# A transformer layer with linear attention and a ternary feed-forward: first V and K tiles slab by slab, last ring slots tile by tile

## The edit

At the start, the identity gets a semaphore of its own and is loaded first, so ScalarE splits the first slab of V before it waits for the small parameters. The first tile is normalised after slab 0 and not after slab 3; the second tile after slab 8 and not after slab 11, and its load is issued at m = 6 and not at m = 8. `project_first` runs the three products slab by slab, each as its slab is split, for V and then for K of tile 0. The bias of V is loaded after slab 11, that of K after slab 15, both formerly after slab 5. The small product for `vfb` moves from bank 2 at the very start to bank 6 before the first K. At the end, the last stage's last four ring entries are no longer worked entry by entry with all four tiles in each: TensorE waits for all four slots and then runs tile 0 through all 16 chunks, then tile 1, and so on, and counts each tile in `y_tile`, on which `pj_half` waits.

```diff
--- before.py
+++ after.py
@@ -218,7 +218,7 @@
             return Hb[:, i * 1024 + hl * 512:i * 1024 + hl * 512 + 512]
 
 
-        par_in, x_in, bias_in = sem("par_in"), sem("x_in"), sem("bias_in")
+        id_in, par_in, x_in, bias_in = sem("id_in"), sem("par_in"), sem("x_in"), sem("bias_in")
         pw_in = [sem(f"pw_in{j}") for j in range(4)]
         pw_hi, pw_split = sem("pw_hi"), sem("pw_split")
         ws_in = [sem("ws_in0"), sem("ws_in1")]
@@ -257,7 +257,7 @@
         l_xb, l_v1, l_rs1, l_x1, l_v2, l_rs2, l_z, l_zh, l_zl = (
             sem("l_xb"), sem("l_v1"), sem("l_rs1"), sem("l_x1"), sem("l_v2"), sem("l_rs2"),
             sem("l_z"), sem("l_zh"), sem("l_zl"))
-        t2_mm, t2_ok = sem("t2_mm"), sem("t2_ok")
+        t2_mm, t2_ok, y_tile = sem("t2_mm"), sem("t2_ok"), sem("y_tile")
         dve_own, act_own, pool_own = sem("dve_own"), sem("act_own"), sem("pool_own")
 
         def wait_slab_out(eng, o):
@@ -323,12 +323,12 @@
                 w = wv_d if m < ND else wk_d
                 sy.dma_start(out=PST[m % 4], in_=w[(m % ND) * 128:(m % ND + 1) * 128, :]
                              ).then_inc(pw_in[m % 4], 16)
-                if m == 5:
-                    sy.dma_start(out=BV, in_=row("bv")).then_inc(bias_in, 16)
-                    sy.dma_start(out=BK, in_=row("bk")).then_inc(bias_in, 16)
-                if m == 8:
+                if m == 6:
                     sy.wait_ge(z_lo, 1)
                     load_x(1)
+                if m == 11:
+                    sy.dma_start(out=BV, in_=row("bv")).then_inc(bias_in, 16)
+            sy.dma_start(out=BK, in_=row("bk")).then_inc(bias_in, 16)
             sy.wait_ge(pw_split, 2 * ND)
             load_slab(0)
             load_slab(1)
@@ -535,29 +535,40 @@
                                    start=False, stop=(s == NT - 1), skip_group_check=True)
                 ins.then_inc(kv_mm, 1)
 
-
-            t.wait_ge(par_in, 16 * 5)
-            for c in range(ND):
-                ins = t.matmul(bank(2)[:, c * 16:(c + 1) * 16], Eb[0:16, c * 128:(c + 1) * 128],
-                               fbt[:], start=True, stop=True)
-            ins.then_inc(vfb_mm, 1)
+            def project_first(b, wh, wl, m0, done):
+
+                for k in range(ND):
+                    t.wait_ge(pw_split, m0 + k + 1)
+                    for j in range(2):
+                        cols = slice(j * 512, (j + 1) * 512)
+                        for pi, (l, w) in enumerate(((0, wh), (1, wh), (0, wl))):
+                            ins = t.matmul(bank(b + j), T4[:, l, k, 0:128], wslab(w, k)[:, cols],
+                                           start=(pi == 0 and k == 0),
+                                           stop=(pi == 2 and k == ND - 1))
+                        if k == ND - 1:
+                            ins.then_inc(done, 1)
+
             t.wait_ge(idb_ok, 1)
             t.wait_ge(z_hi, 1)
             t.wait_ge(z_lo, 1)
             transposes(0, both(ZHL))
 
-            t.wait_ge(pw_split, ND)
-            t.wait_ge(consts, 1)
-            for b in (6, 7):
-                t.matmul(bank(b), zeros_b[:], wv_h[:, 0:512], start=True, stop=False,
-                         skip_group_check=True)
             for s in range(NT):
                 t.wait_ge(te_hi, s + 1)
                 t.wait_ge(te_lo, s + 1)
-                for j in range(2):
-                    if s:
+                if s == 0:
+                    project_first(0, wv_h, wv_l, 0, v_mm)
+                else:
+                    for j in range(2):
                         t.wait_ge(v_ev, 2 * (s - 1) + j + 1)
-                    project(s, j, j, wv_h, wv_l).then_inc(v_mm, 1)
+                        project(s, j, j, wv_h, wv_l).then_inc(v_mm, 1)
+                if s == 1:
+
+                    t.wait_ge(vfb_ok, 1)
+                    t.wait_ge(consts, 1)
+                    for b in (6, 7):
+                        t.matmul(bank(b), zeros_b[:], wv_h[:, 0:512], start=True, stop=False,
+                                 skip_group_check=True)
                 if s:
                     kv_product(s - 1)
                 if s + 1 < NT:
@@ -565,12 +576,18 @@
                     t.wait_ge(z_lo, s + 2)
                     transposes(s + 1, both(ZHL))
                 if s == 0:
-                    t.wait_ge(pw_split, 2 * ND)
-                    t.wait_ge(vfb_ok, 1)
-                for j in range(2):
-                    if s:
+
+                    t.wait_ge(par_in, 16 * 4)
+                    for c in range(ND):
+                        ins = t.matmul(bank(6)[:, c * 16:(c + 1) * 16],
+                                       Eb[0:16, c * 128:(c + 1) * 128], fbt[:],
+                                       start=True, stop=True)
+                    ins.then_inc(vfb_mm, 1)
+                    project_first(2, wk_h, wk_l, ND, kq_mm)
+                else:
+                    for j in range(2):
                         t.wait_ge(kq_ev, 2 * (s - 1) + j + 1)
-                    project(s, 2 + j, j, wk_h, wk_l).then_inc(kq_mm, 1)
+                        project(s, 2 + j, j, wk_h, wk_l).then_inc(kq_mm, 1)
 
             t.wait_ge(ws_split, WQ_LAST + 1)
             for s in range(NT):
@@ -619,6 +636,8 @@
             for k, (kind, g, h, ns) in enumerate(STAGES):
                 base, other = 4 * (k % 2), 4 * ((k + 1) % 2)
                 gcols = slice(g * GS, (g + 1) * GS)
+                if k == len(STAGES) - 1:
+                    ns -= NR
                 for i in range(ns):
                     n = RING0[k] + i
                     slot = RINGb[n % NR]
@@ -767,6 +786,20 @@
                                                stop=(l == 1 and c == ND - 1))
                         ins.then_inc(t2_mm, 1)
 
+            n0 = RING0[-1] - NR
+            for n in range(n0, n0 + NR):
+                t.wait_ge(ring_in[n % NR], 16 * (n // NR + 1))
+            for tt in range(4):
+                tk = slice(tt * 128, (tt + 1) * 128)
+                for i in range(4 * NR):
+                    hi_i = NF - 4 * NR + i
+                    wh = RINGb[(n0 + i // 4) % NR][:, (i % 4) * 512:(i % 4 + 1) * 512]
+                    b = 4 * ((len(STAGES) - 1) % 2) + tt
+                    t.matmul(bank(b), h_pair(hi_i, 0)[:, tk], wh, start=False, stop=False)
+                    ins = t.matmul(bank(b), h_pair(hi_i, 1)[:, tk], wh, start=False,
+                                   stop=(hi_i == NF - 1))
+                ins.then_inc(y_tile, 1)
+
 
         def prog_act(a):
             st = Steps(a, act_own)
@@ -809,25 +842,25 @@
                         slab_hi(n)
 
 
+            a.dma_start(out=ident[:], in_=ident_d).then_inc(id_in, 16)
             a.dma_start(out=Eb[0:16, :], in_=vw_d).then_inc(par_in, 16)
             a.dma_start(out=fbt[:], in_=fbt_d).then_inc(par_in, 16)
-            a.dma_start(out=ident[:], in_=ident_d).then_inc(par_in, 16)
             a.dma_start(out=b1c[:], in_=b1_d).then_inc(par_in, 16)
             a.dma_start(out=gate_c, in_=gate_d.partition_broadcast(128)).then_inc(par_in, 16)
-            a.wait_ge(par_in, 16 * 5)
+            p_hi(0)
+            a.wait_ge(id_in, 16)
             a.copy(ident_b[:], ident[:]).then_inc(idb_ok, 1)
-            for m in range(4):
-                p_hi(m)
             z_affine(0)
-            for m in range(4, ND):
+            for m in range(1, 4):
                 p_hi(m)
             t_lo(0, 0)
-            for m in range(ND, ND + 4):
+            for m in range(4, ND + 1):
                 p_hi(m)
             z_affine(1)
-            for m in range(ND + 4, 2 * ND):
+            for m in range(ND + 1, 2 * ND):
                 p_hi(m)
             a.wait_ge(consts, 1)
+            a.wait_ge(par_in, 16 * 4)
 
 
             for s in range(NT):
@@ -1036,21 +1069,21 @@
             v.memset(half_pow, -0.5)
             v.memset(negone, -1.0).then_inc(consts, 1)
             z_stats(0)
-            for m in range(4):
+            p_lo(0)
+            z_low(0)
+            for m in range(1, 4):
                 p_lo(m)
-            z_low(0)
+            t_hi(0, 0)
             for m in range(4, ND):
                 p_lo(m)
-            t_hi(0, 0)
-            for m in range(ND, ND + 4):
-                p_lo(m)
             z_stats(1)
+            p_lo(ND)
             z_low(1)
-            for m in range(ND + 4, 2 * ND):
+            for m in range(ND + 1, 2 * ND):
                 p_lo(m)
             v.wait_ge(vfb_mm, 1)
             vf3 = vfb[:].rearrange("p (c r) -> p c r", r=32)
-            ps3 = bank(2)[:, 0:128].rearrange("p (c r) -> p c r", r=16)
+            ps3 = bank(6)[:, 0:128].rearrange("p (c r) -> p c r", r=16)
             st.after(v.tensor_copy(vf3[:, :, 0:16], ps3))
             v.tensor_tensor(vf3[:, :, 16:32], ps3, vf3[:, :, 0:16], ALU.subtract
                             ).then_inc(vfb_ok, 1)
@@ -1212,7 +1245,10 @@
 
                 kind, g, h, ns = STAGES[k]
                 q = HALF0[k] + t
```

(5 more changed lines are left out.)

## The program it belongs to

```python
q, k, v = (heads(Wq, bq), heads(Wk, bk), heads(Wv, bv))      # heads: x @ W + b, 16 heads of 64
eq, ek = jax.nn.elu(q), jax.nn.elu(k)
qn = eq / jnp.linalg.norm(eq, axis=-1, keepdims=True)
kn = ek / jnp.linalg.norm(ek, axis=-1, keepdims=True)
kv = jnp.einsum('bhsd,bhse->bhde', kn, v)
ctx = jnp.einsum('bhsd,bhde->bhse', qn, kv) / jnp.float32(math.sqrt(HD))
attn_out = _layernorm(ctx @ Wo + bo + x, g1, be1)
h = _gelu(attn_out @ W1 + b1)
out = _layernorm(h @ W2 + b2 + attn_out, g2, be2)
...
def _bitlinear(x, w_latent):                # weights rounded to -1, 0, 1, times a scale per row
...
h = _bitlinear(x, w_fc) + gate * (x @ v.T @ fast_b.T @ u.T)
r = jnp.maximum(h, 0.0)
return _bitlinear(r * r, w_proj)
...
x = x + _L0_attn_ref(_layernorm(x), ...)    # x is (8, 2048, 1024), FF = 4096
x = x + _L0_ffn_ref(_layernorm(x), ...)
```

## Where the time went without the edit

| what | value |
|---|---|
| time, median of 3 runs | 3316.18 us (3315.51 to 3736.1) |
| the profiled execution's own time | 3307.78 us |
| its span, slowest core (7) | 3306.3 us (cores: 3295.4 to 3306.3) |
| TensorE busy with matmuls | 3096.0 us (94%) |
| VectorE busy | 1239.6 us (37%) |
| ScalarE busy | 738.9 us (22%) |
| GpSimd busy | 352.6 us (11%) |
| granted TensorE clock, core 7 | 0.977 |
| chain that ended last: TensorE, VectorE, DMA, issue | 74%, 7%, 6%, 5% |

### One profiled run, no edit

How to read it: one execution, slowest core, us unless ns; L and a number is a source line. 1 busy time by engine, 2 the same in 40 slices (tenths; PEclk the granted TensorE clock), 3 DMA queues, 4 the chain that set the end, 5 groups by cost and what they waited for, 6 DMA issues and landing times.

```text
span 3306.3 us, 41114 instructions; the slowest of 8 cores (3295.4 to 3306.3 us)
## 1 busy us (share of the span) xinstructions
PE 3096.0 (94%) x15378; PEld 1469.5 (44%) x15378; DVE 1239.6 (37%) x1773; ACT 738.9 (22%) x1039; POOL 352.6 (11%) x308
## 2 busy tenths in 40 slices
PE   5878998995889999999999999999999999999998
PEld 2444454442434444444444444444444444444443
DVE  4434444655986644441035022003412200440311
ACT  3222323652335521111013001002300100220310
POOL 0010111223550000110011000001100000100000
PEclk9888999997999999999999999999999999999999
DMA  5323326556457678643334333333323333332322
GB/s 180 108 84 109 102 83 186 159 178 112 166 178 238 237 217 243 180 140 106 115 104 126 99 118 102 102 120 111 114 93 124 102 102 121 110 103 89 105 89 82
DMA packets 187825, 433.01 MB, mean 131 GB/s; under 512 B 59232, under 2 KB 75744, under 8 KB 187632
## 3 DMA queue, kind: packets, MB, share of 16 engines
q1 hardware_dynamic: 172544, 379.91, 37.1%
q0 software_dynamic: 14592, 50.34, 4.7%
q10 hardware_dynamic: 496, 0.15, 0.0%
HBM read 353.78 MB, written 76.55 MB: 130 GB/s over the span
## 4 chain that ended last, share of the span: by engine, by line
PE 74%; DVE 7%; DMA 6%; issue 5%; POOL 4%; ACT 4%; SPq 0%; DVEq 0%; ACTq 0%; POOLq 0%
PE ps L648 20%; PE ps L655 13%; PE ps L702 7%; PE ps L703 7%; PE ps L697 7%; PE ps L698 7%; PE ps L699 7%; PE ps L524 3%; POOL col L1347 3%; DMA R<-wpj 2%; PE ps L533 1%; DMA R<-wq 1%; DVE R L1029 1%; DVE col L1024 1%; DMA a_res<-R 1%
## 5 line engine op out<-in xcount | busy, mean ns | idle before, releaser
L648 PE MATMUL ps<-T,R 128*128 128x512 bf16 x3072 | 672.1, 380 | 1.2 <-ACT R L926 1.2
L524 PE MATMUL ps<-H,T 128*128 128x512 bf16 x2304 | 511.1, 383 | 4.9 <-DVE vfb L1055 4.0
L655 PE MATMUL ps<-T,R 128*128 128x512 bf16 x2048 | 462.9, 379 | 0.0
L648 PEld LDWEIGHTS ps<-T,R 128*128 128x128 bf16 x3072 | 299.8, 98 | 357.5 <-issue 5.1
L697 PE MATMUL ps<-R,H 128*128 128x512 bf16 x1024 | 388.1, 379 | 2.4 <-ACT R L926 1.5
L702 PE MATMUL ps<-R,H 128*128 128x512 bf16 x1024 | 388.1, 379 | 0.0
L698 PE MATMUL ps<-R,H 128*128 128x512 bf16 x1024 | 388.1, 379 | 0.0
L699 PE MATMUL ps<-R,H 128*128 128x512 bf16 x1024 | 388.1, 379 | 0.0
L703 PE MATMUL ps<-R,H 128*128 128x512 bf16 x1024 | 388.1, 379 | 0.0
L524 PEld LDWEIGHTS ps<-H,T 128*128 128x128 bf16 x2304 | 226.0, 99 | 276.5 <-issue 17.9
L1328 DVE CAST H<-R 128x512 bf16<-128x512 f32 x256 | 123.9, 484 | 540.9 <-ACT R L940 344.1
(11 more groups left out here) (135 smaller groups left out, 2417.3 us busy)
## 6 DMA issues: line engine op xcount, KB each, us to landing
R<-w1s SPq DMA_DIRECT2D x128, 512.0 KB, 3.4
R<-w2s SPq DMA_DIRECT2D x128, 512.0 KB, 3.3
R<-fcs SPq DMA_DIRECT2D x128, 288.0 KB, 2.8
R<-pjs SPq DMA_DIRECT2D x64, 512.0 KB, 3.3
R<-x SPq DMA_DIRECT2D x32, 512.0 KB, 5.4
R<-w1t SPq DMA_DIRECT2D x32, 512.0 KB, 5.5
w1s<-R SPq DMA_DIRECT2D x32, 512.0 KB, 4.4
R<-w SPq DMA_DIRECT2D x32, 512.0 KB, 5.6
```

Of the source, the lines that this page charges most:

```text
L524: ins = t.matmul(bank(b), T4[:, l, k, ts], wslab(w, k)[:, cols], start=(pi == 0 and k == 0), stop=(pi == 2 and k == ND - 1))
L648: ins = t.matmul(bank(b), slot[:, o:o + 128], T4[:, l, c, gcols], start=(pi == 0 and c == 0), stop=(pi == 2 and c == ND - 1))
L655: t.matmul(bank(b), slot[:, c * 128:(c + 1) * 128], T4[:, l, c, gcols], start=(l == 0 and c == 0), stop=False)
```

## Forecast, written ahead of the run

TensorE was taken to bound the middle, left alone, with gains at two ends where it waits: 9.5 us (start) + 4.0 us (end) = 13.5 us, so 3316.2 - 13.5 = 3302.7 us; predicted 3302.5 us, range 3292 to 3313.

## Timing with the edit

New time over old: 0.9959, so close to no change.

The changed kernel takes 3302.73 us (median of seven) beside 3314.94 us for the kernel before on the same chip; the ratio is 0.9959 with a 95% interval of [0.9948, 0.9971], so 0.4% faster, about 13.6 us and clear of noise. In some executions of every kernel the cores of one die run long at a lower granted clock (here 3788.49 and 3416.3 us after, 3736.1 us before), and the ratios and comparisons leave those executions, or those cores of them, out. The profiled execution took 3299.79 us, its slowest core (6) spans 3297.5 us, the others 3283.3 to 3296.4 us.

What follows compares the result with a forecast made beforehand.

Steps and rivals of the forecast that it cites:

- The start's gain is what the last split moves: Start: the gain equals the shift of the last weight slab's split, not how early V or K of tile 0 finish.
- a chain through VectorE and DMA: Loop over the tiles, after the start: it was said to run as a chain through VectorE and DMA; no size given.
- V and K of tile 0 slab by slab: Start: how early V or K of tile 0 are done was said not to set the gain; no size given.
- The size of the start: Start: last split near 46.5 us instead of 55.9 us, 9.5 us gained (5 to 14).
- The first split: Start, ScalarE: splitting of the first weight slab should begin about 6 us earlier.
- half of the 4.3 us: Start, ScalarE: half of the 4.3 us idle wait for the statistics of tile 1 should go.
- The three tiles finished under TensorE's work: End: with three tiles finished under TensorE's work, the last store follows at the first one's place, 7.9 us less.
- the wait on the last slot: End: TensorE stands for the last ring slot's load, 3.3 + about 0.6 us = 3.9 us.
- The net of the end: End: 7.9 us saved at the last store, less TensorE's 3.9 us wait, net 4.0 us gained.
- The sum: Whole kernel: 9.5 us at the start plus 4.0 us at the end, 13.5 us gained.
- The strongest way to the other side: Rival: VectorE's evictions held as before, start gains nothing; end wait drops clock, tail costs 5 us net: 3321 us.

## Review

### Why the prediction was right, and where its terms were off

**The main cause.** The kernel became faster because the splitting of the weights at the start begins earlier. ScalarE had waited for five small parameters until 13.6 us; now it waits for its first weight slab alone, until 9.0 us (the slowest core of each trace; all other figures here are means over the eight cores unless a core is named, and "three traces" are those of the changed kernel, of its new start with the old end, in which the last four ring entries are worked entry by entry, and of the changed kernel with its one wait for four ring slots split up, each at the first use of its slot). With only the wait for the parameters put back into the changed kernel, the last slab was split at 53.8 us instead of 48.5 us in the three traces (54.2 us before the change), and the loop over the tiles reached its second step at 108.3 us, where the kernel before had it (108.2 us; 102.5 us in the three). The bias loads, moved out from between the slabs, are a second cause of rough size: with them put back alone, the last split came at 51.1 us, in one trace. Taken apart, 5.3 and 2.7 us are more than the 5.7 us between 54.2 and 48.5 us, so the two overlap or the second is too high; the traces don't tell which.

**The start's gain is what the last split moves.** This step held as far as the sixteenth tile. The split moved by 6.4 us in the trace of the change, the first K eviction by 7.3 us, the second step of the loop by 6.2 us, and the sixteenth, 400 us later, by 8.0 us. With the wait for the parameters put back the sixteenth step came at 507.9 us, against 508.2 us before the change and 501.3 us in the three traces. The loop passes the shift on; that it does so as a chain through VectorE and DMA was not tested apart.

**V and K of tile 0 slab by slab add nothing.** The prediction took them to be off the path, and this held. With both computed after all of their slabs, as before, the first K eviction stayed at 63.6 us (62.8 us in the changed kernel), and the second step came at 101.4 us, 0.6 us earlier. What was not foreseen is their small cost: TensorE is done early, stands 4.7 to 6.4 us, and runs the first product of K and V at the half clock (granted clock 0.52 on core 6, 1.00 before it), 3.69 us instead of 2.25 us.

**The size of the start: 9.5 us forecast, 5.7 us measured at the last split, 8.8 us in one trace where the last stage begins.** The last split was forecast at 46.5 us, from 55.9 us on the slowest core, and came at 47.8 us; the three traces average 48.5 us. Two terms were too large. The first split was to start 6 us earlier and started 4.9 us earlier (15.2 to 10.3 us), because it now waits for the weights' own load. And half of the 4.3 us in which ScalarE stands for the statistics of tile 1 was to go. In the three traces that pause is still 3.2 to 3.6 us long, and what was saved was lost behind it: the loads of slabs 13 to 15 are tied to buffers that come free after the pause, and on core 6 of the changed kernel ScalarE stands 2.5 and 1.5 us for slabs 13 and 14, where in the kernel before the last four slabs waited for nothing. With the normalisation back at its old place the last split was no later (48.0 us, one trace). This step of the prediction failed; as far as that one trace shows, this part of the change brings nothing.

**The end: 7.9 us saved.** The three tiles finished under TensorE's work were to save this much, and did: from the end of TensorE's work to the last store it is 2.1 us and was 10.0 us.

**The end: 3.9 us forecast for the wait on the last slot, 5.6 us measured.** This term was mis-sized. TensorE is idle for 3.66 us in the slowest core (3.3 to 3.7 us in the eight, 3.5 us on average), a little less than forecast, but eight of the matmuls behind it start 0.43 us apart and not 0.22 us, which costs 8 x 0.21 = 1.7 us more; on two of the eight cores it is fourteen. The granted clock in the 4.1 us behind the wait is 0.59, most of it at the half level (1.2 GHz) and the rest at the full one (2.4 GHz), and it had been 1.00 in the 33 us ahead of the wait. The prediction's sum left this out; it named a drop of the clock only in its account of how the kernel could get slower. The net of the end is therefore 7.9 - 5.6 = 2.3 us and not 4.0 us. With the wait for each slot moved to its first use, TensorE's last stage took 55.3 us as in the old kernel and not 60.9 us, at a granted clock of 1.00, so all 5.6 us belong to that wait and none to the order of the tiles. The Trainium skill, in "TensorE: Matmul & The Clock Gate", section "Wait — 56ns, not 53.3ns?", gives 426.7 and 215.7 ns from start to start for 512 columns at the two levels; the trace of the changed kernel agrees, with 427 and 216 ns on core 6.

**The sum.** 9.5 + 4.0 = 13.5 us were forecast, 3302.5 us against 3302.73 us measured. The close hit is partly luck. 3302.73 us is the median of seven executions, and the five that are compared have a median of 3299.79 us. The traces show 8.8 + 2.3 = 11.1 us in the mean over the cores, so both terms were somewhat too large, while the timing has 13.6 us with an interval of about 10 to 17 us. Part of that difference is the trace of the kernel before: its execution took 3307.78 us, and the seven timed ones of that kernel 3311.61 us or more. How much of the start's 8.8 us in these traces is carried gain and how much scatter stays open: with the same start and the old end the last stage began only 3.2 us earlier than in the trace of before, and between the sixteenth step and the last stage, where the program is the same, the traces take from 2721 to 2727 us. The timing is the better witness: the new start with the old end measured 0.9963 [0.9945, 0.9981], about 12 us. Beside the full change's 0.9959 that can't show the 2.3 us of the end, which are read inside the traces alone.

**The strongest way to the other side.** A late bias of K and slab-paced products at the half clock were to hold VectorE's evictions as long as before. They don't. On core 6 of the changed kernel the eviction of V of tile 0 begins at 50.35 us, directly behind the addition to the bias of K at 49.49 us, and TensorE's K product had ended at 56.4 us (44.82 + 11.62), 8.5 us before its eviction began at 64.93 us. VectorE waits for neither. The other half of this way, that the wait at the end also drops the clock, came true, but took 5.6 us of the 7.9 us and not more than all of them.

### What to carry to other kernels

Ask of each wait at the start what it really needs: a single semaphore for five small loads had held the first slab for a load that was used much later, and taking it off was worth more than all reordering of the products behind it, which moved the first K eviction by 0.8 us. When work is reordered so that it can finish piece by piece, place the waits for its inputs at their first use; one joint wait for four slots took back 5.6 of 7.9 us here, a third of it through the clock of the matmuls after the pause. The Trainium skill points the same way in "DMA: Bandwidth & Descriptors", section "Rules for kernel authors", where it says to issue a DMA early, compute, and wait on its semaphore late; with the wait moved to each slot's first use the last stage took 55.3 us against 60.9 us, which bears it out.

### What the runs showed of the hardware

What a pause of TensorE does to its clock was not the same each time. The first product of K and V (16 matmuls) takes 2.02 us at the full clock and up to 3.76 us at the half clock, and the eight traces of eight cores each show it 64 times. After pauses of 0 to 3.0 us it took 2.02 us on 15 of 18 cores and 2.4 us on three; after 3.1 to 3.8 us it took 2.02 us on three of nine and 3.0 to 3.75 us on six; after 4.5 to 6.4 us it took 3.25 us or more on all 37. At the end TensorE was idle for 3.3 to 4.2 us after a long stretch at the full clock in all 40 core records of the five kernels that wait for four slots at once: 28 of them show seven to nine matmuls at the half clock behind it, nine show 12 to 14, and three show none (3.4 to 3.5 us idle). A wait can thus cost half as much again after it is over (3.66 us and 1.7 us on the slowest core).

The load that had held ScalarE in the kernel before, the last of the five small ones, moved 0.5 KB and took 10.6 us to land. It had been issued at 2.9 us, beside the first weight slabs of 512 KB; the slabs issued in the first 20 us took 7.6 us (median).

The two bias loads, one row written to 128 partitions each (512 KB), took 7.3 and 11.2 us to land in the kernel before. With them ahead of slab 6, ScalarE waited 4.0 to 8.5 us for that slab on the eight cores, and 0.7 to 3.2 us in the trace of the change.

Equal programs on the eight cores of one chip end 11 and 14 us apart (3295.4 to 3306.3 us before, 3283.3 to 3297.5 us after), with granted clocks within 0.005 of each other. Much of this goes by pairs. In the trace of the change, in each pair of neighbouring cores (0 and 1, 2 and 3, and so on) the one that began its first slab 0.85 to 2.33 us later ended 8 to 12 us later; over the eight traces this order holds in 28 of 32 pairs. Why is open. A gain of a few microseconds is only seen in means over the cores, or inside one trace.
